# Dealing out embedding-row gathers anew among GpSimd's products

**Profiler page.** One profiled execution on the slowest core, in us unless ns is written; L12 is line 12 of the kernel. 1 busy time (PEld: TensorE's weight loads), 2 busy tenths in 40 slices (PEclk: granted clock), 3 DMA queues, 4 the chain that ended last, 5 costly groups with the idle time before them and its releaser, 6 DMA issues.

```text
span 649.4 us, 8955 instructions
## 1 busy us (share of the span) xinstructions
PE 599.2 (92%) x3046; PEld 243.9 (38%) x3046; DVE 585.7 (90%) x384; ACT 355.3 (55%) x665; POOL 444.4 (68%) x305
## 2 busy tenths in 40 slices
PE   4398998979999996999999999999999999999988
PEld 3252322224443351433543343433443343433434
DVE  5759999978899997799999999999999999999873
ACT  0172755608475570846657382927666582828361
POOL 5677886887978875788878798787958460706220
PEclk9689999989999997999999999999999999999999
DMA  6899999992999689575897949994999959891000
GB/s 178 183 239 262 206 238 211 266 188 61 238 225 254 131 234 216 174 173 117 248 216 228 204 142 210 249 228 99 220 211 219 211 174 233 245 215 28 1 2 1
DMA packets 60175, 119.82 MB, mean 185 GB/s; under 512 B 15271, under 2 KB 33734, under 8 KB 60054
## 3 DMA queue, kind: packets, MB, share of 16 engines
q1 hardware_dynamic: 41798, 111.02, 69.7%
q10 hardware_dynamic: 10768, 6.53, 4.1%
q0 software_dynamic: 7584, 1.96, 3.9%
HBM read 115.27 MB, written 5.25 MB: 186 GB/s over the span
## 4 chain that ended last, share of the span: by engine, by line
PE 53%; DVE 15%; issue 10%; POOL 8%; ACT 7%; DMA 3%; SPq 2%; DVEq 0%; ACTq 0%; POOLq 0%
PE acc L956 45%; DVE z_dve L518 10%; POOL emb L436 4%; POOL z_pool L461 4%; DVE z_dve L538 3%; ACT xq L758 2%; PE psm L1067 2%; PE psm L1059 2%; ACT xs L704 2%; SPq L415 2%; ACT xq L704 2%; ACT xq L741 2%; DMA x_hi<-x0t 2%; DMA x_rot<-in_tbl_dram 2%; DVE x0b L685 1%
## 5 line engine op out<-in xcount | busy, mean ns | idle before, releaser
L518 DVE TENSOR_TENSOR z_dve<-xq,x0b 128x2048 f32<-128x2048 f32 x179 | 398.8, 2280 | 20.1 <-ACT xq L712 8.0
L956 PE MATMUL acc<-z_dve,w_cin 128*64 128x512 f32 x1688 | 386.9, 597 | 15.5 <-DVE z_dve L518 8.6
L436 POOL DMA_INDIRECT emb<-in_tbl_dram,ids_all x224 | 218.7, 976 | 79.1 <-issue 67.9
L461 POOL TENSOR_TENSOR z_pool<-x0b,xs 128x2048 f32<-128x2048 f32 x45 | 205.3, 4565 | 82.1 <-ACT xs L704 81.7
L956 PEld LDWEIGHTS acc<-z_dve,w_cin 128*64 128x64 f32 x1688 | 126.0, 137 | 242.7 <-issue 168.0
L741 ACT ACTIVATE xq<-acc 64x512 f32<-64x512 f32 x64 | 36.5, 570 | 134.1 <-PE acc L956 133.4
L956 PE MATMUL acc<-z_pool,w_cin 128*64 128x512 f32 x360 | 89.6, 613 | 11.4 <-POOL z_pool L461 11.4
L538 DVE TENSOR_TENSOR z_dve<-xq,x0b 128x1024 f32<-128x1024 f32 x64 | 76.1, 1217 | 19.6 <-ACT xq L741 17.2
L704 ACT ACTIVATE xs<-acc 64x512 f32<-64x512 f32 x124 | 73.3, 592 | 8.9 <-issue 7.1
L758 ACT ACTIVATE xq<-acc 32x512 f32<-32x512 f32 x128 | 72.2, 564 | 1.9
L712 ACT ACTIVATE xq<-acc 32x512 f32<-32x512 f32 x128 | 72.2, 564 | 1.7
(11 more groups left out here) (99 smaller groups left out, 247.2 us busy)
## 6 DMA issues: line engine op xcount, KB each, us to landing
x0b<-x0t SPq DMA_DIRECT2D x120, 512.0 KB, 14.5
x_rot<-x0t SPq DMA_DIRECT2D x60, 512.0 KB, 8.9
x_rep<-x0t SPq DMA_DIRECT2D x15, 512.0 KB, 6.5
x0b<-x0t SPq DMA_DIRECT2D x16, 256.0 KB
emb<-in_tbl_dram,ids_all POOLq DMA_INDIRECT x224
x0t<-emb_t ACTq DMA_DIRECT2D x28, 128.0 KB
w_cin<-in_L_rec_W_dram SPq DMA_DIRECT2D x16, 64.0 KB, 2.9
x_lo<-x0t SPq DMA_DIRECT2D x15, 64.0 KB
```

Source lines behind the costliest of these rows:

```text
L436: nc.gpsimd.indirect_dma_start(out=rows[:, D * f:D * f + D], out_offset=None, in_=tables[f], in_offset=bass.IndirectOffsetOnAxis(ap=ids_al ...
L461: nc.gpsimd.tensor_tensor(z_pool[:, n % ZP_SLOTS, :, :], x0b[b % 2][:, 2 * j:2 * j + 2, :], xs[l - 1][:, :].unsqueeze(1).broadcast_to([P, ...
L518: nc.vector.tensor_tensor(z_dve[:, base % Z_SLOTS, :, :], in0.unsqueeze(1).broadcast_to([P, 2, N]), in1, ALU.mult).then_inc(z_made, 1)
L956: ins = nc.tensor.matmul(acc[l][K * side:K * side + K, :], weights[c], z[:, c, NH * side:NH * side + NH], start=start and c == 0, stop=sto ...
```

**Old kernel.**

| what | value |
|---|---|
| median of 3 runs | 651.48 us (649.6 to 653.12) |
| the profiled execution | 651.22 us, span 649.4 us |
| PE (TensorE) busy | 599.2 us, 92% |
| DVE (VectorE) busy | 585.7 us, 90% |
| POOL (GpSimd) busy | 444.4 us, 68% |
| ACT (ScalarE) busy | 355.3 us, 55% |
| GpSimd product, 128x2048 (L461) | x45, mean 4565 ns |
| VectorE product, 128x2048 (L518) | x179, mean 2280 ns |
| gather on GpSimd (L436) | x224, mean 976 ns |
| block 4, second product of layer 1 on GpSimd | ends at 213.14 us, TensorE starts on it at 213.77 us |

**Computes.**

```python
e = jnp.stack([tbl_0[ids[:, 0]], ..., tbl_31[ids[:, 31]]], axis=1)   # 1024 x 32 x 16
x0, xk = e, e
for W in (W0, W1, W2):                       # 32x32x64, then 32x64x64 twice
    xk = relu(einsum('bmd,bhd,mhk->bkd', x0, xk, W))
    outs.append(sum(xk, axis=2))
z = concatenate(outs, axis=1)
h = concatenate([z, dense_ctx], axis=1)
h = maximum(h @ W_top1 + b_top1, 0)
h = maximum(h @ W_top2 + b_top2, 0)
y = h @ W_top3
```

**Modification.** The numbers of gathers in the three runs of blocks 1 to 5 are changed, and the stop in block 1 is taken out. Block 1 goes from (5, 11, 6) to (6, 8, 5), block 2 from (5, 6, 5) to (5, 7, 5), blocks 3 and 4 to (5, 8, 5), block 5 to (1, 5, 5); all later blocks keep (5, 6, 5). The count of gathers issued by the end of blocks 1 to 6 was 62, 78, 94, 110, 126, 142 and is 59, 76, 94, 112, 123, 139. The last gathers fall in block 12, five instead of two.

```diff
     def gathers(b):
 
-        return (14, 2, 6) if b == 0 else (5, 11, 6) if b == 1 else (5, 6, 5)
+        return {0: (14, 2, 6), 1: (6, 8, 5), 2: (5, 7, 5), 3: (5, 8, 5), 4: (5, 8, 5), 5: (1, 5, 5)}.get(b, (5, 6, 5))
 
     def gather_stops(b):
 
         if b == 0:
             return [(5, (1, 0) + l1_order(0)[3]), (10, (1, 0) + l1_order(0)[6])]
-        if b == 1:
-            return [(10, (0, 2, 0))]
         return []
```

**Outcome.** Faster: a run takes 2.2% less time than it did.

The changed kernel took 637.30 us, median of 10 runs (636.80 to 639.11), against 651.74 us of the kernel before, also 10 runs (649.48 to 655.23). The ratio is 0.9779, with a 95% interval of 0.9755 to 0.9802. The profiled execution after has a span of 636.7 us where the one before had 649.4 us: 12.7 us less. Busy times hardly differ (TensorE 596.1 us after 599.2 us, VectorE 585.3 after 585.7).

The account below looks back on a forecast made before the run. TensorE and VectorE were taken to share the limit, with TensorE waiting for GpSimd's products: 651.5 - 4.7 - 7.9 = 638.9 us with the gap behind the product, about 643 with it ahead; likeliest 640.0, range 636.5 to 647.0.

Parts of the forecast that it names:

- Where the time went: Blocks 2 and 5: TensorE waits 3.60 and 5.87 us for GpSimd's late second products; VectorE's idle 4.74 and 7.97 us is winnable.
- Block 2: Term for block 1's new dealing: TensorE no longer waits for block 2's second product, -4.7 us.
- VectorE can give back only its own idle time after that product: Block 2, after GpSimd's second product: the gain is limited to VectorE's idle time of 4.74 us.
- GpSimd was to reach block 2's second product 5.6 us sooner: Block 1: 19 gathers instead of 22 and no 3.64 us stop bring GpSimd there roughly 5.6 us sooner.
- Block 5: Term for block 5: the 8.33 us issue gap should fall behind GpSimd's second product, -7.9 us; if ahead, 4 us come back.
- a place in GpSimd's own instruction stream: Block 5, before its fourth gather: reading of the 8.33 us gap, by which new dealing should put it behind the second product.
- one gather instead of five goes ahead of the second product: Block 5: with 112 gathers handed out instead of 110, this should leave the gap behind the product; VectorE's 7.97 us idle goes.
- The charge for the runs of eight gathers: Middle of blocks 3 and 4: GpSimd's next products come three-quarters to two us later each; charged nothing to half a microsecond.

**Why the prediction was right, and where its mechanism was wrong.**

**Where the time went: right.** The prediction said that TensorE's waits for GpSimd's late products in blocks 2 and 5 were the cost, and that VectorE's idle time behind each was what could be won: 4.74 and 7.97 us, to 638.9 us, with 640 us as the likeliest single figure. Both idle times are gone. By rows of the timelines, from the start of block 1 to block 3 the profiled execution took 94.54 us instead of 100.32 us, and from there to block 5 71.61 us instead of 79.53 us; from block 5 to block 7 it took 71.60 us both times. The kernel took 637.30 us after 651.74 us.

**The main cause.** GpSimd no longer keeps TensorE waiting (11.4 us in four waits before, none after). Two things did it. Three gathers fewer in block 1, and no stop there that makes them wait for TensorE, bring block 2's second product forward: with the dealing of blocks 1 to 3 alone the kernel took 645.67 us against 652.20 us. And an issue gap of 8.33 us, in which GpSimd stood ahead of a gather with no releaser in the profile, is gone from ahead of block 5's second product: with the dealing of blocks 4 and 5 alone the kernel took 647.01 us against 652.20 us, its lowest run 643.21 us.

**Block 2: right in kind, a microsecond short.** The term was 4.7 us and measured 5.8 us. The step "VectorE can give back only its own idle time after that product" took one idle stretch. Up to block 3 VectorE also lost 0.30 us in front of another product, 0.35 us more than after in front of the next block's (1.87 and 1.52 us), and 0.36 us in a slower fold of sums (1.90 and 1.54 us): with the 4.74 us that is 5.75 us. TensorE's waits of 1.06, 0.91 and 3.60 us and its slower matmuls (1.40 us) add up to 6.97 us; they were not won whole, because VectorE was already busy without a break from 86.18 us to 142.77 us. One number on the way does not follow from its rows: GpSimd was to reach block 2's second product 5.6 us sooner, but the stop (3.64 us) and three gathers fewer (1.24 us each) make 7.4 us. By the timelines it came 6.1 us sooner, counted from VectorE's first products of block 1, and stood 1.56 us for ScalarE on the way.

**Block 5: right in size, wrong in mechanism.** The step that failed is the reading of the gap as "a place in GpSimd's own instruction stream", with the gap to fall behind the product. One and four extra instructions near the head of GpSimd's program did not move it: 8.18 and 8.31 us, ahead of the same gather. In the changed kernel it fell nowhere. That the size (7.9 us) came out is in part luck: the gap left its place ahead of the product, though not for the reason given. It belongs to the 127th gather, which starts 2.7 to 2.9 us after the last packet of the 125th in all six profiled executions that show the gap. Before, gathers 124 to 126 went out back to back while SyncE issued a set of loads (230.00 to 240.12 us); the 124th was issued at 237.66 us, and its first packet moved at 243.94 us, so the 127th had to sit out the whole delay. In the changed kernel two more gathers have gone out by block 5, so the 125th belongs to block 4: its last packet ended at 235.13 us, and the 127th was not due before 240.73 us.

**What of the dealing carried block 5.** The prediction put it on "one gather instead of five goes ahead of the second product". That was not needed for nearly all of it: with five ahead again and the count of block 4 kept, the kernel took 638.40 us against 652.85 us (ratio 0.977, the whole change 0.9779). The same kernel with six gathers instead of eight in the middle of block 4 took 645.67 us. The two gathers more by the end of block 4 carried the term. One ahead takes away a last wait of 1.87 us in the profile (block 3 to block 5 in 71.6 instead of 73.7 us), and about 1 us of the median, 638.40 against 637.30 us, taken on different occasions.

**The term that was missing.** The medians differ by 14.4 us, the terms sum to 12.6. One microsecond is the shortfall of block 2. The rest fits a cost that the first profile did not show: the kernel before varied by 5.75 us between the highest and lowest of 10 runs, the changed one by 2.31 us. In three of the five profiled executions with the old blocks 1 to 3 (the kernel before profiled again, the one with one memset more, the one with blocks 4 and 5 dealt alone) the load of x_hi, an input of GpSimd's small extra product, kept GpSimd idle for 3.07 to 6.43 us in block 3; in the first and the last TensorE then waited 2.3 us more in block 4. The profile from which the terms were read was the cheapest of its kind: the four executions with the old dealing throughout took 79.53 to 83.89 us from block 3 to block 5, with waits of TensorE in block 5 of 5.87 to 8.48 us. The three profiles with the new blocks 1 to 3 show no such wait there. That the new dealing of the front prevents it is argued from these eight profiles; no run isolated why the loads land sooner.

**The charge for the runs of eight gathers.** For the eight gathers in the middle of blocks 3 and 4 the prediction charged nothing to half a microsecond. The whole change shows no wait behind them. With blocks 4 and 5 dealt alone and the loads late, TensorE waited 1.15 us for the product behind block 4's run of eight.

**What to carry to other kernels.**

When one engine both computes and issues many transfers, look at the row of its longest unexplained gap across several kernels and name it by count: which gather of all it is, not only which line or block. Then compare it with the end of the packets of the transfers before it. If it is tied to a count, moving a couple of transfers across a block border may be enough, so that the one which must wait comes when its forerunners have landed; and judge what is won by the idle time of the engine that is next to bound the kernel.

**What the runs showed of the hardware.**

**The 127th gather.** Of 237 gathers of 32 packets each, one, where it was due sooner, started only 2.70 to 2.90 us after the last packet of the last but one (six profiled executions), with nothing in the program to ask for it; others start with up to six in flight (the 118th with five). One or four instructions more ahead of it did not move the gap, and with the new dealing and five gathers ahead of block 5's second product it stood at the second gather of the run instead of the fourth. Loaded DMA engines alone don't make it: in the first execution gathers 109 to 112 waited as long for their first packet as the 124th (6.2 to 6.3 us) and went out 0.30 us apart. Why it is that one stays open. It is always table 17 of tile 4, but table 17's gathers of the other tiles show no gap; no run put another gather in 127th place, and none changed the number of packets per gather, which would tell whether it is a count of packets or of gathers. The Trainium skill, in "DMA: Bandwidth & Descriptors", section "Terms", says that GpSimd's way of issuing writes descriptors to rings in SBUF. A ring that comes round would fit, but no run here shows a ring or its length.

**A gather's row is not its transfer.** In block 5 of the profile a gather is 0.94 to 0.99 us long. The last packet of the 124th ended at 245.86 us, 7.2 us after its row did (238.65 us). The Trainium skill, in "Perfetto Trace Analysis", section "DMA Instruction — SWDGE (GPSIMD)", says that the profiler's end of such an instruction is when its descriptors have been generated and not when the data has moved; this trace agrees.

**A stall can cost more than its length.** TensorE's 5.87 us of standing was followed by matmuls at a granted clock of 0.71 over the 11.6 us that take in the wait (between its two levels, 1.2 and 2.4 GHz), eight of them in 3.68 us and not 1.89 us. The wait of 1.87 us in the kernel with five gathers ahead of block 5's second product was followed by eight in 1.94 us. The length of the wait alone does not decide: in block 4, a wait of 2.32 us in the second execution of the kernel before was followed by eight in 3.44 us at a granted clock of 0.54, and one of 2.31 us with blocks 4 and 5 dealt alone by eight in 1.94 us at 1.00. What made the difference is open.
